# Idle products of TensorE in the last three attention slots, and the probabilities' padding cleared by GpSimd

**Trace summary.** How to read it: one execution, slowest core, us unless ns; L and a number is a source line. 1 busy time by engine, 2 the same in 40 slices (tenths; PEclk the granted TensorE clock), 3 DMA queues, 4 the chain that set the end, 5 groups by cost and what they waited for, 6 DMA issues and landing times.

```text
span 3274.0 us, 61093 instructions
## 1 busy us (share of the span) xinstructions
PE 3014.7 (92%) x23224; PEld 1778.6 (54%) x23224; DVE 1797.4 (55%) x2819; ACT 1452.0 (44%) x2792; POOL 655.0 (20%) x1069
## 2 busy tenths in 40 slices
PE   8638989999998989999999899999999899999996
PEld 4225763333795763333696673333597674333496
DVE  3673954444365964444355883444455684444455
ACT  2536752222466662222356662222356773222354
POOL 0011531111101541111100451111200452111100
PEclk9759999999999999999999999999999999999998
DMA  3000020000000011000000011000000011000000
GB/s 145 0 0 1 3 102 0 0 0 0 1 1 1 3 61 41 0 0 0 1 1 1 2 60 43 0 0 0 1 1 1 2 41 45 0 0 0 0 1 20
DMA packets 6878, 47.41 MB, mean 14 GB/s; under 512 B 672, under 2 KB 1320, under 8 KB 5032
## 3 DMA queue, kind: packets, MB, share of 16 engines
q1 hardware_dynamic: 6696, 44.83, 3.5%
HBM read 43.23 MB, written 1.61 MB: 14 GB/s over the span
## 4 chain that ended last, share of the span: by engine, by line
PE 78%; DVE 12%; ACT 6%; issue 4%; DMA 0%; POOL 0%; SPq 0%; ACTq 0%; DVEq 0%; POOLq 0%
PE ps L402 76%; DVE memory L949 2%; DVE memory L951 2%; PE ps L617 2%; DVE memory L960 2%; DVE memory L774 1%; ACT memory L1258 1%; ACT memory L1268 1%; ACT dec_sb L1241 0%; ACT memory L1241 0%; DVE lstm_sb L779 0%; DVE memory L962 0%; DVE memory L942 0%; DVE lstm_sb L926 0%; ACT L1110 0%
## 5 line engine op out<-in xcount | busy, mean ns | idle before, releaser
L402 PE MATMUL ps<-lstm_sb,hidden 128*64 128x512 f32 x6272 | 1379.3, 592 | 6.7 <-POOL hidden L1457 6.7
L402 PEld LDWEIGHTS ps<-lstm_sb,hidden 128*64 128x64 f32 x6272 | 443.7, 137 | 792.5 <-issue 682.1
L1305 ACT ACTIVATE hidden<-ps 128x512 f32<-128x512 f32 x196 | 117.0, 597 | 723.0 <-PE ps L402 714.8
L1451 POOL COPY memory<-hidden 128x128 f32 (+1 forms) x196 | 80.3, 410 | 1204.5 <-DVE hidden L1016 1204.5
L1003 DVE TENSOR_TENSOR cell<-cell,hidden 128x256 f32<-128x256 f32 x196 | 83.5, 426 | 330.2 <-ACT hidden L1305 330.2
L1435 POOL TENSOR_TENSOR memory<-memory 128x784 f32<-128x784 f32 x128 | 194.8, 1522 | 268.0 <-DVE memory L962 268.0
L990 DVE COPY ps<-bias 128x1024 f32<-128x1024 f32 x200 | 243.3, 1218 | 3.8 <-PE ps L402 3.8
L402 PE MATMUL ps<-lstm_sb_rounded,hidden_rounded 128*128 128x392 f32 x768 | 231.2, 349 | 2.2 <-ACT memory L1110 2.2
L1005 DVE TENSOR_TENSOR hidden<-hidden 128x256 f32<-128x256 f32 x196 | 83.4, 425 | 210.3 <-ACT hidden L1307 210.3
L402 PE MATMUL ps<-mixed_rounded,hidden_rounded 128*128 128x392 f32 x576 | 177.1, 373 | 22.6 <-DVE memory_rounded L1043 17.6
L402 PE MATMUL ps<-lstm_sb_rounded,dec_sb_rounded 128*128 128x392 f32 x544 | 187.5, 345 | 0.0
(11 more groups left out here) (270 smaller groups left out, 5031.8 us busy)
## 6 DMA issues: line engine op xcount, KB each, us to landing
lstm_sb<-in_lstmw SPq DMA_DIRECT2D x4, 4096.0 KB, 13.7
dec_sb<-in_decw SPq DMA_DIRECT2D x4, 1926.5 KB, 7.1
memory<-in_patches SPq DMA_DIRECT2D x4, 1568.0 KB, 15.0
enc_sb<-in_encw SPq DMA_DIRECT2D x4, 1416.0 KB, 10.5
mixed<-in_patches SPq DMA_DIRECT2D x4, 784.0 KB, 15.6
bias<-in_lstmb SPq DMA_DIRECT2D x4, 512.0 KB, 14.4
out<-acc SPq DMA_DIRECT2D x1, 1568.0 KB, 5.1
lstm_sb<-in_tokw SPq DMA_DIRECT2D x1, 676.5 KB
```

The source lines that it names most:

```text
L402: return pe.matmul(o, l, r, start=start, stop=stop, **kw)
L1305: A(gate[:, 0:2 * DF], ps[:, 2 * par, :], ACT.Sigmoid).then_inc(gates, 1)
```

**Timings so far.**

| what | before |
|---|---|
| time, median of 3 (lowest to highest) | 3270.99 us (3261.45 to 3272.66) |
| the profiled execution: its own time, its span | 3275.8 us, 3274.0 us |
| mean granted TensorE clock of the span | 0.946 |
| PE busy | 3014.7 us (92%) |
| DVE busy | 1797.4 us (55%) |
| ACT busy | 1452.0 us (44%) |
| POOL busy | 655.0 us (20%) |
| clearing of the padding, L979 | 12 instructions of 258 ns, from 308.2 to 2561.6 us |
| granted clock, 340 to 452 us (slots of the first expert) | 1.00 |
| granted clock, 1208 to 1221, 1959 to 1972, 2710 to 2723 us (last slots and what follows, experts 2 to 4) | 0.59, 0.60, 0.60 |

**Task.**

```python
# h: 64 images x 49 tokens x 128 features, after a patch embedding and a gated recurrence (both run once)
h = h + ffn(layernorm(h))

def ffn(x):                       # 4 experts, D = 256, 16 heads of 16
    w = softmax(x @ router_w + router_b)
    return sum(w[..., e] * expert(x, e) for e in range(4))

def expert(x, e):
    h = ln(relu(x @ ew1 + eb1) @ ew2 + eb2)              # encoder
    q, k, v = split(h @ aiw + aib)
    a = softmax(einsum('bhqd,bhkd->bhqk', q, k) * SCALE)   # 49 x 49 for each head
    h = (a @ v) @ aow + aob
    mem = concat(lstm_forward(h), lstm_backward(h))      # 49 steps one after the other
    g = sigmoid(relu(mem @ sw1 + sb1) @ sw2 + sb2) * tanh(relu(mem @ tw1 + tb1) @ tw2 + tb2)
    return ln(relu(g @ dw1 + db1) @ dw2 + db2)
```

**Change tried.** In slots 29, 30 and 31 TensorE makes six further products, between the two halves of the turning. They are 128x128 by 128x512 products of bfloat16 data that write PSUM bank 7, which nothing reads. The clearing of the three probability tiles' padding is moved from VectorE to GpSimd, ahead of GpSimd's own clearing of `vodd`, and VectorE's waits for the affine of chunks 0 to 3 and for `var` of chunks 4 to 7 are taken out; its wait for `v_cleared`, which GpSimd raises after its clearings, stays.

```diff
+IDLE_SLOTS = (29, 30, 31)
+WARMING = 6
...
+                def stay_busy():
+
+                    pe.wait_ge(proj_kept, e * ALL_KEPT + KEPT["o", 1, NCH - 3])
+                    for _ in range(WARMING):
+                        mm(ps[:, 7, :], avg_bf[:, 0:P], avg_bf.unsqueeze(1).broadcast_to([P, 2, 2 * P]))
...
                     for x in beside[:1]:
                         project(*x)
+                    if u in IDLE_SLOTS:
+                        stay_busy()
                     if u >= LAG:
                         turn_probs(u - LAG, 1)
...
                 for m in (0, 1):
                     v_keep(m, 0)
-                for c in S4:
-
-                    dve.wait_ge(en[c].sem, en[c].before(e, 1))
-                for c in range(STREAMS, NCH):
-                    dve.wait_ge(en[c].sem, en[c].after(e, "var"))
                 dve.wait_ge(v_cleared, e + 1)
-
-                for v in prob:
-                    V.memset(v[:, :, T:TP], 0.0)
                 for u in range(SCORE_SLOTS):
                     slot(u)
...
                     pool.wait_ge(en[c].sem, en[c].after(e, "var"))
                 held(pool)
 
+                for v in prob:
+                    G.memset(v[:, :, T:TP], 0.0)
                 G.memset(vodd, 0.0).then_inc(v_cleared, 1)
```

**Effect.** Run time stayed within half a per cent, down by 0.28%.

| what | before | after |
|---|---|---|
| time, median of 18 runs each | 3264.43 us (3257.49 to 3274.75) | 3256.68 us (3250.17 to 3260.09) |
| ratio after/before | | 0.9972 (95% interval 0.9963 to 0.9981) |
| traced execution, its time | 3275.8 us | 3250.17 us |
| mean granted clock of the span | 0.946 | 0.956 |

The change is worth 0.28%, which is 0.0028 x 3264 = 9.1 us (6.2 to 12.1). The two traced executions differ by 25.6 us, nearly three times that. Of it 17.7 us lie in the four attentions (from the first q that ScalarE keeps to the first LSTM activation), 6.6 us in the three passages from one expert's LSTM through decoder and encoder to the next attention, the rest ahead of the first and behind the last LSTM.

What follows compares the result with a forecast made beforehand. Start of attention bounded by ScalarE's own work (1.1 us), end by TensorE at the low clock (3.6 less 0.7, 2.9 us): 4.0 us an expert, 16 us for four, giving 3255 us, between 3246 and 3267 us.

Steps and rivals of the forecast that it cites:

- within half a per cent: Whole kernel: time changes by no more than 0.5% either way; chance 0.48.
- faster by more: Whole kernel: time falls by over 0.5%; chance 0.48.
- The bound at the start of the attention: Slot 0: VectorE ready some 2.5 us earlier, but ScalarE busy until 309.71 us, so the exponential moves up by 1.1 us.
- the idle products hold the clock through the slots: End of attention, from slot 31 on: with the clock kept up, the path through TensorE loses 3.6 us.
- the 3.6 us that were summed up: End of attention: 0.45 us on each of three turning steps, 0.3 on two value products, 0.95 bfloat16, 0.7 output projections.
- the size of the gain from the clock: End of each expert's attention: 3.6 us saved, less 0.7 us for what remains of the idle products' cost, leaves 2.9 us.
- The cost of the idle products: Slots 29 to 31: six cost 1.4 us, partly in an existing 0.59 us pause; 0.7 us taken off for what remains.
- The way to the other side: Slots 29 to 31: clock falls anyway, turning some 2 us a slot later, about 3290 us; slower by over 0.5%: 0.04.
- the rival account: Behind the attention, from the experiments: LSTM, decoder or next encoder hands the gain back, 1.5 us or more an expert; no chance given.

**Why the prediction came near in time and was nearly twice too large in the gain.**

The main cause of the measured outcome: both parts of the change work and their gains add. With the clearing of the padding moved from VectorE to GpSimd and nothing else the kernel took 5.5 us less (ratio 0.9983), as the first exponential of each expert's attention comes 1.26 us earlier. With the idle products alone it took 3.9 us less (ratio 0.9988), as TensorE's low clock behind the last slots is rarer and shorter (attention goes in 32 slots; the products stand in the last three, 29 to 31). The whole change measured 0.9972. The forecast was 16 us off a base of 3270.99 us; it is 9.1 us off a base that more runs put at 3264.43 us. So the forecast of 3255 us against 3256.68 us measured owes part of its closeness to luck with the base (16 us off 3264.43 us would have been 3248 us), and "within half a per cent" came true where "faster by more" had the same chance.

The bound at the start of the attention was read rightly. VectorE was thought to come free 2.5 us earlier, with ScalarE's own work as the next limit, hence 1.1 us for an expert. The traces show 12.6 us from the first q that ScalarE keeps to the first exponential before and 11.35 us after, to a hundredth or two in all twelve experts of three traces each, 1.26 us, and the gain is still there at slot 29. GpSimd's clearings delay nothing: VectorE goes from its copies straight to the maximum. On top comes some 0.2 us for an expert on the way to slot 29, for which the cause is open.

That the idle products hold the clock through the slots was right in most experts, and not in all. With them, in the first trace, the transposes of slot 31 take 0.60 us in place of 1.11 us and the stretch from slot 31 to the first LSTM activation 22.1 us, with the granted clock at 1.00. Where the clock is low for 13.65 us from slot 30 on it takes 25.4 us, so the 3.6 us that were summed up are 3.3 us in that case. But the clock fell for 3.4 us within slot 30 in one of twelve experts with the whole change, and in one of four with the idle products alone.

The step that failed is the size of the gain from the clock: 3.6 us, less 0.7 us for the cost of the products, was charged to every expert of every execution. It came from one trace, in which all four experts had 13.65 us of low clock behind slot 30. In two more traces of the same kernel the clock was low there for 3.4, 3.4, 6.8 and 13.7 us, and for 3.4, 6.8, 13.7 and 13.7 us, and the stretch took 22.1 to 25.5 us, in the mean of the three traces 24.6 us. On the other side the changed kernel is not free of it either. In three of twelve experts a low piece still came behind the last idle product or at the first LSTM products and cost 1.6 us, or 3.5 us where both came, so its mean is (22.17 + 23.37 + 23.00) / 3 = 22.85 us. The term is 24.61 - 22.85 = 1.8 us, and perhaps less, as two of the three executions traced before took longer than most (3275.8 and 3274.0 us, against a median of 3264.43 us).

The cost of the idle products was taken as 0.7 us and is about 0.6 us. From the maximum of slot 29 to that of slot 31 the three traces before took 8.19 us in the mean, those after 8.75 us. TensorE pauses in slot 30 with and without the change. Before, the pause was 0.16 to 1.28 us and came after the scores in eleven of twelve experts (in the other it was 2.33 us and came in slot 28). With six more products ahead it was 0.71 to 1.89 us, the last two products of the scores came behind it in all twelve, and VectorE waited 0.10 to 1.28 us for them. The two slots took 10.44 us in the expert with 1.89 us, where the clock fell too. Part of what the products cost is thus a collision with this pause, which the prediction did not have.

The way to the other side that the prediction named, that the clock falls all the same, each idle product takes 0.47 us and the kernel some 3290 us, did not come about: the low clock met the six products in one slot of one expert out of twelve (2.45 us in place of 1.46 us), and the longest of 18 runs took 3260.09 us.

Net, the idle products bring 1.8 - 0.6 = 1.2 us for an expert, 4.8 us in all, which fits the 3.9 us measured for them alone (1.0 to 6.9) and not the 2.9 us for an expert of the forecast. The clearing brings 4 x 1.26 = 5.0 us, or 5.8 us with the 0.2 us, against 5.5 us measured (1.6 to 9.5).

That the gain is real but handed back behind the attention was the rival account, and no trace bears it out. The 49 LSTM steps took 352.64 to 352.78 us in every trace, and the passage from there through decoder and encoder 211.4 to 214.7 us before and 212.2 to 214.4 us after; it varies as much within one kernel as between the two.

**What to carry to other kernels.**

A stretch at the low clock in one trace is one draw. Before it is charged to a kernel, look at several traces or at the spread of the run times (3257 to 3275 us here), and multiply by the mean over stages and executions. Idle products protect the time in which they run, here in all but one of twelve experts, and not the gaps behind the last of them, where the clock fell in three of twelve. Whether a few more ahead of those gaps would pay was not tried. Ask, too, which later product they push into a pause. A wait whose removal is bounded by another engine's own work can be sized from one trace to a tenth of a microsecond or two, as it repeats in every stage.

**What the runs showed of the hardware.**

- The granted clock of the same program falls at different places in different executions. In the first trace of the kernel before an expert took 750.87 to 751.03 us from first exponential to first exponential, and the low clock came at the same place each time; in the second trace the experts drifted from 22.1 to 25.4 us for the same stretch. The Trainium skill, TensorE: Matmul & The Clock Gate, Part 1, states that the hardware's count of activity is "free-running" and does not restart with the kernel. The traces agree as far as they can show it: with no edit, the low clock behind slot 30 lasted between 3.4 and 13.7 us.
- The clock fell to 1.2 GHz although TensorE was never idle for more than 1.25 us at a time from 446 us to the fall at 454 us; it was busy for 1.08 of the 3 us from 450 to 453 us in the first trace. In the second trace of the same kernel it was busy for 1.95 of the same 3 us, and the clock fell at 453.7 us for 3.4 us. In the first trace of the changed kernel it was busy for 2.02 us of them and the clock stayed at 1.00.
- A low piece need not cost anything: 3.4 us of it between 453.7 and 457.1 us, where VectorE sets the pace, left the stretch at 22.13 us in the second trace before; 3.4 us of it after slot 31, where the chain runs through TensorE, cost 1.6 us in the changed kernel.
- TensorE has pauses that the profile puts down to issue, in slots 28 to 30 and of differing length. In slot 30 they were 0.16 to 1.28 us before and 0.71 to 1.89 us with the idle products. In slot 28 one of 2.33 us came in the third trace before and one with the clearing alone, and one of 2.60 us with the idle products alone; the clock was low for 3.4 us there each time, and the way to slot 29 took 141.1 to 141.65 us in place of 137.3 to 137.5 us. The pauses lie in or just after the time of the 4 MB load of the LSTM's weights (a mean DMA share of 0.73 from 436 to 452 us in the first trace); that the load causes them was not tried.
